# A four-layer graph network on one core: early scatter and gather blocks behind the stage ahead, edge rows of a partition side by side in DRAM, the sort's flag store in rows of 96 and 1

## The chip, the cores and the metric

The kernel runs on 1 core of one Trainium2 chip. The metric is the time of one execution on the device in microseconds (us); lower is better. Engines are named as in the profile: PE (TensorE, matrix product), DVE (VectorE), ACT (ScalarE), POOL (GpSimd) and SP (SyncE, which here only starts transfers). ACT and SP start ordinary transfers, on one DMA queue each (q10 and q1); POOL starts the indirect ones (gather and scatter by a table of row numbers), on q0. All queues are served by the same 16 DMA engines.

## The reference, cut to what matters

100000 nodes with 64 features and 50000 edges `src -> dst` (sorted by `dst`, whose density falls with the node number; `src` is uniform). Four layers run one after another, each added to its input and normalised:

```python
x = layernorm(x + mlp(segment_sum/max/mean(edge_attr, src)))          # layer 0
x = layernorm(x + mean_k relu(A relu(A x W0 + root0) W1 + root1))     # layer 1, A = D^-1/2 w D^-1/2, sums by dst
x = layernorm(x + segment_sum(w * x[dst], src) @ W.T + b)             # layer 2
x = layernorm(x + segment_sum(norm * (x @ W)[dst], src) + b)          # layer 3
```

All is float32. What costs time is that rows are gathered from node tables by edge, summed over runs of equal keys, and scattered back to node tables.

## The kernel before

The edges are padded to 50176 and cut into NB = 98 blocks of 512, each held as 4 columns (TB) of 128 partitions. A table of 128 row numbers is what one indirect DMA of POOL takes, so a pass over all edges is 98 x 4 = 392 such instructions. The program is a list of stages; a stage is one block of code for each engine, and all engines meet at a barrier before the next one (`b.clear()`). In order, with the names that rows show:

- sort stage: edges sorted by `src`, 128 x 512 keys on DVE. ACT copies the edges' own data into `joined` and stores it as `e_rows`; SP fills the node table m0. At the end ACT stores the 0/1 flags of equal neighbours, 97 rows of 512 (L1465), and waits for it. (All of setup and an unsorted-input branch run ahead of it.)
- totals stage: counts and inverse roots per edge, mostly DVE; POOL has nothing to do.
- mlp stage (`edge_mlp_phase`): POOL gathers `e_rows` by sorted position into `mlp_got` (392 gathers, a ring of 4 blocks, and 12 other indirect DMAs for the degree table `nd`); DVE scans sums and maxima and does a part of the `nd` work in each block (NODE_STEP), PE multiplies, ACT stores `mlp_rows` and, behind each store, 256 KB of a constant fill of table m1. The last step is the store of `nd` from 125 partitions.
- l0 stage (`first_norm_phase`): SP loads the 98 blocks of `mlp_rows` back into a ring `l_staged` of 4, POOL scatters each with 4 indirect DMAs into m0, and counts in `landed` the blocks that have arrived. ACT loads 60 chunks of 1664 nodes of x and m0; before it loads a chunk of m0 it waits (`hold_scattered`) for as many landed blocks as the table `blocks` says for that chunk. PE adds, DVE and ACT normalise, ACT stores x1.
- p1 stage (`message_phase`): POOL gathers x1 by edge; sums over runs of `dst` go to `sums1`, the gathered rows to `x1_edges`; ACT also fills the second half of m1.
- conv stage (`conv_phase`): POOL gathers `sums1` (392), SP loads `x1_edges`, DVE scales, multiplies by factors, scans, and writes `conv_stage` (a ring of 2), which ACT stores as `conv_rows`.
- l1 stage (`root_norm_phase`): as l0, with `conv_rows` into m1, blocks and chunks taken from the last to the first, and more DVE work per chunk; writes x2.
- p3 stage (as p1, from x2, with `pairs` as a second output and half of the fill of m23), norm stage (`norm_message_phase`: gathers `sums2`, stores to `pairs`, the other half of the fill) and t stage (`two_norms_phase`: scatters `pairs` into m23, both last norms, writes the output).

A gather of the stage after next reads what the stage ahead computed, by edge, in any order, so p1, conv, p3 and norm can only start when the stage ahead has landed whole. A scatter stage reads the blocks of the stage ahead in their own order.

Edge blocks go to DRAM and back by this view (L2054): row `i p` of a block is partition p, column i.

```python
sp.dma_start(staged[:, s], rows[blk * TB * P:(blk + 1) * TB * P, :].rearrange("(i p) c -> p i c", p=P)
```

POOL ends the mlp, conv and norm stages with a wait for its own gathers, and starts the next stage with the first scatter once SP has staged block 0.

## Time and profile before

| what | value |
| --- | --- |
| median of 3 runs | 4722.6 us (4721.01 to 4727.16) |
| profiled execution, its own time | 4721.23 us |
| its span, first to last instruction | 4719.2 us |
| POOL busy | 3218.5 us, 68% |
| DVE busy | 2843.0 us, 60% |
| PE busy | 2468.1 us, 52% |
| ACT busy | 871.8 us, 18% |
| bytes moved | 837.03 MB, mean 177 GB/s |

Busy time is that of the engine's own instructions; the about 0.3 us between two indirect DMAs of POOL is listed as idle time "issue", though POOL cannot use it for anything else. The times are those of one execution; start times are counted from its first instruction. In a timeline row the columns are start, duration, engine, line and tiles, and in brackets the idle time ahead of it and what ended it; an engine's name with a q (SPq, ACTq) is the start of a transfer, not its end. A row of engines in a stretch gives its bounds and length in us, the busy us (and instructions) of PE, PEld, DVE, ACT and POOL, the granted clock of PE, the busy share of the 16 DMA engines and GB/s. A row of waits gives us in total, number of waits and the longest.

### The profile page before, as it was taken

The page shows a single profiled execution, that of the slowest core. Times are in us where ns is not written, and L with a number is a line of the kernel's source. Part 1 is how long each engine was busy: PE and PEld are TensorE (multiplying, and loading weights), DVE is VectorE, ACT ScalarE, POOL GpSimd, SP SyncE. Part 2 cuts the span into 40 slices and gives each one's busy share as a digit, 9 for nine tenths or more (in the row PEclk, how much of TensorE's full clock was granted, in tenths as well). Part 3 has the DMA queues.
Part 4 walks back from the last instruction along what each step waited for, and adds up shares of the span by engine and source line. Part 5 has one row for each costly group of instructions (what it writes and reads, how often), then busy time and mean ns, then how long its engine had stood idle before and what let it go on. Part 6 is the DMA issues. An engine that isn't in the chain of part 4 may idle for free. (4 is left out here: it accounts for less than half of the span.)

```text
span 4719.2 us, 49161 instructions
## 1 busy us (share of the span) xinstructions
PE 2468.1 (52%) x8374; PEld 1606.5 (34%) x8374; DVE 2843.0 (60%) x5023; ACT 871.8 (18%) x2123; POOL 3218.5 (68%) x3177
## 2 busy tenths in 40 slices
PE   1148777455543333456565656645554554645554
PEld 0025455222221111244444444434443443422222
DVE  5879689344544444456567898944443665636566
ACT  1013333111110000122223333300000111112222
POOL 1047777677767777677766777467776777767775
PEclk9985555676765555677887777755555555566777
DMA  5525555566655655688887888657776899968887
GB/s 165 194 54 130 121 134 124 145 199 195 201 175 142 153 151 153 126 135 144 139 148 238 278 273 264 212 144 175 177 175 138 149 147 138 158 201 286 283 285 244
DMA packets 984375, 837.03 MB, mean 177 GB/s; under 512 B 611332, under 2 KB 777198, under 8 KB 983497
## 3 DMA queue, kind: packets, MB, share of 16 engines
q10 hardware_dynamic: 560330, 520.79, 34.8%
q0 software_dynamic: 101504, 110.91, 18.3%
q1 hardware_dynamic: 322428, 204.11, 16.3%
q8 instruction: 36, 0.59, 0.1%
q14 instruction: 77, 0.63, 0.0%
HBM read 452.12 MB, written 399.28 MB: 180 GB/s over the span
## 5 line engine op out<-in xcount | busy, mean ns | idle before, releaser
L1681 POOL DMA_INDIRECT p_got<-x,p_get x784 | 788.9, 1006 | 327.5 <-issue 218.5
L1023 POOL DMA_INDIRECT mlp_got<-e_rows,from_i x392 | 403.2, 1029 | 320.6 <-issue 316.4
L1735 PE MATMUL p_turned<-ident,p_msg 128*64 128x128 f32 x784 | 203.3, 415 | 582.9 <-DVE p_msg L1774 582.9
L2068 POOL DMA_INDIRECT m<-l_staged,S_put_i_table x392 | 405.4, 1034 | 145.3 <-issue 111.5
L2068 POOL DMA_INDIRECT m<-l_staged,D_put_i_table x392 | 400.7, 1022 | 150.5 <-issue 112.7
L1869 POOL DMA_INDIRECT conv_pair<-sums,conv_get x392 | 394.0, 1005 | 158.1 <-issue 114.3
L2068 POOL DMA_INDIRECT m<-t_staged,S_put_i_table x392 | 403.3, 1029 | 144.4 <-issue 108.5
L2493 POOL DMA_INDIRECT n_got<-sums,n_get x392 | 396.6, 1012 | 139.5 <-issue 117.0
L2174 PE MATMUL l_root_ps<-root,l_xt 128*128 128x256 f32 (+1 forms) x846 | 300.4, 523 | 209.9 <-DVE l_pre L2195 209.9
L1735 PEld LDWEIGHTS p_turned<-ident,p_msg 128*64 128x64 f32 x784 | 105.1, 158 | 630.2 <-issue 490.7
L2174 PEld LDWEIGHTS l_root_ps<-root,l_xt 128*128 128x128 f32 (+1 forms) x846 | 217.9, 272 | 296.1 <-issue 241.5
L2353 PE MATMUL l_both<-l_x,ident 128*128 128x512 f32 (+1 forms) x242 | 167.4, 786 | 266.4 <-DMA l_m<-m 238.2
L2687 PE MATMUL t_both<-t_x,ident 128*128 128x512 f32 (+1 forms) x242 | 173.3, 813 | 248.0 <-DMA t_m<-m 230.7
L2561 PE MATMUL n_res<-l3w,n_tot 64*128 64x64 f32 x784 | 189.9, 421 | 210.8 <-DVE n_tot L2611 210.8
L2561 PEld LDWEIGHTS n_res<-l3w,n_tot 64*128 64x128 f32 x784 | 174.2, 325 | 252.2 <-issue 219.2
L1706 ACT ACTIVATE p_feats<-p_got 128x256 f32<-128x256 f32 x196 | 81.6, 416 | 964.5 <-DMA p_got<-x,p_get 964.5
L1785 DVE TENSOR_TENSOR_SCAN p_tot<-p_flags,p_tot,p_turned 64x512 f32<-64x512 f32 x196 | 248.3, 1267 | 0.1
L2364 DVE TENSOR_REDUCE l_stat<-l_both 128x13 f32<-128x832 f32 (+1 forms) x61 | 61.9, 1015 | 285.2 <-PE l_both L2353 285.2
L2004 DVE SCALAR_TENSOR_TENSOR conv_stage<-conv_res,D_root_table,root_b 128x128 f32<-128x128 f32 x392 | 109.8, 343 | 181.6 <-DMA conv_rows<-conv_stage 180.6
L1083 PEld LDWEIGHTS mlp_res<-w,mlp_hid 128*128 128x128 f32 x784 | 182.2, 320 | 95.7 <-issue 95.7
L1765 DVE TENSOR_SCALAR S_end_root_table<-p_got 128x4 f32 (+1 forms) x98 | 18.4, 188 | 309.4 <-DMA p_got<-x,p_get 309.4
L1940 PE MATMUL conv_pt<-ident,conv_pair 128*128 128x128 f32 x392 | 82.1, 346 | 227.9 <-DVE conv_pair L1974 227.9
(411 smaller groups left out, 5953.8 us busy)
## 6 DMA issues: line engine op xcount, KB each, us to landing
m<-fill ACTq DMA_DIRECT2D x390, 256.0 KB
l_m<-m ACTq DMA_DIRECT2D x60, 832.0 KB
t_m<-m ACTq DMA_DIRECT2D x60, 832.0 KB
x<-l_row ACTq DMA_DIRECT2D x60, 442.0 KB
l_x<-x ACTq DMA_DIRECT2D x60, 442.0 KB
m<-fill_m SPq DMA_DIRECT2D x60, 429.0 KB
l_m<-m ACTq DMA_DIRECT2D x60, 429.0 KB
x<-l_row ACTq DMA_DIRECT2D x60, 429.0 KB
```

What stands on the lines that cost most here:

```text
L1023: nc.gpsimd.indirect_dma_start(got[:, q, i, :], None, rows[:, :], bass.IndirectOffsetOnAxis(ap=from_i[:, at:at + 1], axis=0), bounds_check ...
L1083: ins = nc.tensor.matmul(res[:, s, i * D:(i + 1) * D], hid[:, s, i * P:(i + 1) * P], g.w2[:, :], start=True, stop=True)
L1681: nc.gpsimd.indirect_dma_start(got[:, q, i, :], None, table[:, :], bass.IndirectOffsetOnAxis(ap=get[:, at:at + 1], axis=0), bounds_check=l ...
L1735: ins = nc.tensor.transpose(turned[:, s, i * P:(i + 1) * P], msg[:, s, i, :], g.ident[:, :])
L1785: nc.vector.tensor_tensor_scan(tot[:, s, :], flags[:, s, :], turned[:, s, :], tot[:, 1 - s, TB * P - 1:TB * P], ALU.mult, ALU.add).then_in ...
L1869: nc.gpsimd.indirect_dma_start(pair[:, q, i, 0:D], None, table[:, :], bass.IndirectOffsetOnAxis(ap=get[:, at:at + 1], axis=0), bounds_chec ...
L2068: nc.gpsimd.indirect_dma_start(table[:, :], bass.IndirectOffsetOnAxis(ap=o.put_i[:, at:at + 1], axis=0), staged[:, s, i, :], None, bounds_ ...
L2174: ins = nc.tensor.matmul(root_ps[0:p, i * 2 * D:(i + m) * 2 * D], xt[0:m * D, s % 2, i // 2 * p:(i // 2 + 1) * p], g.root1[0:m * D, 0:m * ...
L2353: ins = nc.tensor.matmul(both[0:p, s, a * D:e * D], g.ident[0:p, 0:p], part[0:p, s, a:e, 0:D], start=start, stop=not start)
L2493: nc.gpsimd.indirect_dma_start(got[:, q, i, :], None, sums[:, :], bass.IndirectOffsetOnAxis(ap=get[:, at:at + 1], axis=0), bounds_check=li ...
L2561: ins = nc.tensor.matmul(res[:, s, i * D:(i + 1) * D], tot[:, s, i * P:(i + 1) * P], weight[:, :], start=True, stop=True)
L2687: ins = nc.tensor.matmul(both[0:p, s, a * D:e * D], g.ident[0:p, 0:p], part[0:p, s, a:e, 0:D], start=start, stop=not start)
```

## The change

The change has seven parts.

1. The view of edge rows in DRAM becomes `(p i) c`: a partition's four rows of a block stand side by side, in `mlp_rows`, `x1_edges`, `sums1`, `conv_rows`, `x2_edges`, `sums2` and `pairs`. The four rows of a partition become one run of 1 to 2 KB where they were four of 256 to 512 bytes (the stores into half of `pairs` stay four runs of 256 bytes). The table `place` gives the row at which an edge now stands.
2. `FirstGathers`: the first AHEAD = 3 blocks of mlp gathers (12 instructions) are issued in the totals stage, and the ring `mlp_got` has 8 blocks for 4. The positions of the 12 node-table DMAs move by 3 blocks (ROW_AT, PIECES_AT, GOT_AT).
3. `Scatter`: the first EARLY = 4 blocks of each scatter (16 instructions) are issued by POOL at the end of the mlp, conv and norm stages, where it waited for its gathers before; SP stages them there, behind its last loads, and two blocks more.
4. In the D order (l1) the early blocks are the tenth to thirteenth from the end (LATE = 9), and the count that a chunk waits for becomes min(c + 4, max(c, 13)) for c.
5. Both halves of the fill of m1 go to the mlp stage, behind each store of `mlp_rows`; the halves of m23 go to p1 and p3. The norm stage has no fill left. ACT's and SP's code of the mlp stage is written out (`straight`) where it was a loop.
6. The sort's flag store of 97 rows becomes one of 96 and one of 1.
7. `joined` is stored in 8 pieces for 4, through a ring of half the size.

```diff
-    def wait_for(n):
-        pool.wait_ge(sent[n % RING], 16 * TB * (n // RING + 1))
-        pool.sem_inc(landed, 1)
-    for n in range(NB):
...
+EARLY = 4
+LATE = 9
+class Scatter:
...
+    def stage(self, sp, n):
+        s, blk = n % RING, self.o.block_at(n)
+        if n >= RING:
+            sp.wait_ge(self.sent[s], 16 * TB * (n // RING))
+        sp.dma_start(self.staged[:, s], self.rows[blk * TB * P:(blk + 1) * TB * P, :].rearrange("(p i) c -> p i c", p=P)
+                     ).then_inc(self.staged_in[s], 16)
...
+    def begin(self, nc, pool):
+        limit = pool.to_reg(N - 1)
+        for n in range(EARLY):
+            self.scatter(nc, pool, limit, n)
+
+    def go_on(self, nc, pool):
+        limit = pool.to_reg(N - 1)
+        for n in range(EARLY, NB):
+            self.scatter(nc, pool, limit, n)
+            for k in range(n - 1) if n == EARLY else (n - 2,):
+                self.land(pool, k)
...
@@ totals_phase
+                    for blk in range(AHEAD):
+                        first.gather(nc, limit, blk)
@@ edge_mlp_phase
-ROW_AT, PIECES_AT, GOT_AT = 12, 42, 55
+ROW_AT, PIECES_AT, GOT_AT = 15, 45, 58
...
-                for q in range(4):
-                    pool.wait_ge(got_in[q], 16 * TB * quads_seen(q))
+                early.begin(nc, pool)
...
+                for n in range(EARLY):
+                    sp.wait_ge(sent[n % 2], 16 * (n // 2 + 1))
+                    early.stage(sp, n)
                 sp.wait_ge(t.table_ready, 1)
                 sp.dma_start(table.rearrange("(p n) c -> p n c", p=ND_P), g.fill_nd[:, :, :]).then_inc(t.stored, 16)
+                for n in range(EARLY, EARLY + 2):
+                    sp.wait_ge(sent[n % 2], 16 * (n // 2 + 1))
+                    early.stage(sp, n)
...
-                    fill_rows(act, fill, blk, filled)
+                    for fill in fills:
+                        fill_rows(act, fill, blk, filled)
@@ sort_phase
-                act.dma_start(o.flags[1:(NB - 1) * wide + 1].rearrange("(r n) -> r n", n=wide), same[0:NB - 1, :]
-                              ).then_inc(stored, 16)
+                for a, e in ((0, 96), (96, NB - 1)):
+                    act.dma_start(o.flags[a * wide + 1:e * wide + 1].rearrange("(r n) -> r n", n=wide), same[a:e, :]
+                                  ).then_inc(stored, 16)
@@ message_phase, conv_phase, norm_message_phase
-                    return dram[bass.ds(blk * (TB * P), TB * P), :].rearrange("(i p) c -> p i c", p=P)
+                    return dram[bass.ds(blk * (TB * P), TB * P), :].rearrange("(p i) c -> p i c", p=P)
```

Two places show what moves on the engines. The first is POOL's own order from the end of the sort stage to the start of the l0 stage. Each UNCONDITIONAL_BRANCH is the end or start of a stage; m0 is the node table of l0, `deg_row_of`, `packed` and `deg_got` belong to the `nd` table. Before:

```order
L1414 UNCONDITIONAL_BRANCH
L165 ISA x2
L986 UNCONDITIONAL_BRANCH
L1023 DMA mlp_got<-e_rows,from_i 128x34 x48
L996 DMA deg_row_of<-deg_put_rows,deg_row_at 125x512
...
L1010 DMA deg_got<-packed,deg_at 125x2400
L1023 DMA mlp_got<-e_rows,from_i 128x34 x172
L985 UNCONDITIONAL_BRANCH
L165 ISA
L2339 UNCONDITIONAL_BRANCH
L2068 DMA m0<-l0_staged,S_put_i_table 100000x66 x392
```

And of the change:

```order
L815 UNCONDITIONAL_BRANCH
L974 DMA mlp_got<-e_rows,from_i 128x34 x12
L813 UNCONDITIONAL_BRANCH
L165 ISA
L1022 UNCONDITIONAL_BRANCH
L974 DMA mlp_got<-e_rows,from_i 128x34 x48
...
L974 DMA mlp_got<-e_rows,from_i 128x34 x160
L2118 DMA m0<-l0_staged,S_put_i_table 100000x66 x16
L1021 UNCONDITIONAL_BRANCH
L165 ISA
L2399 UNCONDITIONAL_BRANCH
L2118 DMA m0<-l0_staged,S_put_i_table 100000x66 x376
```

12 gathers have moved ahead of the mlp stage's barrier and 16 scatters ahead of the l0 stage's; the total of each kind is the same. The conv and norm stages end in the same way, with 16 scatters ahead of the barrier and 376 behind it.

The second place is SP at the end of the conv stage. There L1885 (before) and L1923 (after) load `x1_edges`, L758 and L768 a row of factors for each block. Before:

```order
L1885 DMA conv_pair<-x1_edges 128x4x64
L758 DMA conv_factors<-D_factors_dram 128x512 x2
L1858 UNCONDITIONAL_BRANCH
L2145 UNCONDITIONAL_BRANCH
L2051 DMA l1_staged<-conv_rows 128x4x128 x98
```

And of the change:

```order
L1923 DMA conv_pair<-x1_edges 128x4x64
L768 DMA conv_factors<-D_factors_dram 128x512 x2
L2110 DMA l1_staged<-conv_rows 128x512 x6
L1897 UNCONDITIONAL_BRANCH
L2209 UNCONDITIONAL_BRANCH
L2110 DMA l1_staged<-conv_rows 128x512 x92
```

Six of the 98 staging loads now stand ahead of the barrier, and behind the last load of factors, which SP starts only when DVE has multiplied block 95 (of 0 to 97). The destination of a load of 128x4x128 has become 128x512, one run for each partition.

## Rows read from the trace of the kernel before

**Rows 1.** the page of the profile: span, and busy time by engine
```profile
span 4719.2 us, 49161 instructions
...
PE 2468.1 (52%) x8374; PEld 1606.5 (34%) x8374; DVE 2843.0 (60%) x5023; ACT 871.8 (18%) x2123; POOL 3218.5 (68%) x3177
...
```

**Rows 2.** POOL's gathers of the conv stage: busy, mean ns, idle ahead and what ended it
```profile
...
L1869 POOL DMA_INDIRECT conv_pair<-sums,conv_get x392 | 394.0, 1005 | 158.1 <-issue 114.3 <-PE conv_pt L1940 31.7 <-DVE conv_get L1963 12.1
...
```

**Rows 3.** first and last start (us) of POOL's groups, by tile
```profile
L1023 POOL DMA_INDIRECT mlp_got<-e_rows,from_i x392: 992/997/1904, 290.9 to 829.0; - x196
...
L1869 POOL DMA_INDIRECT conv_pair<-sums,conv_get x392: 991/997/1272, 1932.0 to 2471.0; - x196
...
L2493 POOL DMA_INDIRECT n_got<-sums,n_get x392: 991/997/1252, 3616.5 to 4135.5; - x196
...
L2068 POOL DMA_INDIRECT m<-t_staged,S_put_i_table x392: 977/982/1825, 4161.7 to 4683.2; - x196
```

**Rows 4.** timeline of the sort's end, the totals stage and the mlp stage's start
```profile
...
259.36 0.50 ACTq L1465 DMA_DIRECT2D S_flags_dram<-sort_same  x1
...
262.63 0.21 DVE L1631 TENSOR_SCALAR S_blocks<-sort_many_ps 1x61 int32<-1x61 f32 x1
271.42 0.34 SPq L806 DMA_DIRECT2D S_tot_flags<-S_flags_dram  x1
...
290.91 1.20 POOL L1023 DMA_INDIRECT mlp_got<-e_rows,from_i  x1 [201.45 <-issue]
...
```

**Rows 5.** DMA queue q10 from 259 to 272 us: packets, MB, share of 16 engines
```profile
...
q10 hardware_dynamic: 102, 0.20, 4.8%
...
```

**Rows 6.** engines in stretches: two of mlp, then conv, l1 and norm stages
```profile
...
470.00:650.00 180.00, 127.21 (x433) 86.26 (x430) 118.14 (x145) 54.78 (x182) 139.14 (x135) 0.55 0.53 127
650.00:830.00 180.00, 140.43 (x475) 93.42 (x476) 170.36 (x187) 62.74 (x208) 138.84 (x136) 0.57 0.56 126
1932.00:2471.00 539.00, 314.83 (x1392) 216.99 (x1391) 309.63 (x645) 118.36 (x189) 393.00 (x391) 0.80 0.85 137
2555.00:3022.00 467.00, 301.12 (x1050) 221.25 (x1050) 422.06 (x550) 162.83 (x349) 360.05 (x352) 0.76 0.83 268
3616.00:4136.00 520.00, 275.19 (x1124) 216.03 (x1124) 319.80 (x757) 60.64 (x193) 396.10 (x392) 0.50 0.87 142
...
```

**Rows 7.** timeline of the mlp stage's end and the l0 stage's start
```profile
...
828.98 0.99 POOL L1023 DMA_INDIRECT mlp_got<-e_rows,from_i  x1 [0.30 <-issue]
...
833.90 0.28 SPq L1045 DMA_DIRECT2D nd<-fill_nd  x1
...
856.15 1.03 POOL L2068 DMA_INDIRECT m<-l_staged,S_put_i_table  x1 [26.18 <-DMA l_staged<-mlp_rows]
...
```

**Rows 8.** who waited for whom in the conv stage: us, waits, longest wait
```profile
...
DVE conv_stage L2004 <- DMA conv_rows<-conv_stage: 175.8, 67, 8.1
...
```

**Rows 9.** DMA queues in the conv stage: packets, MB, share of 16 engines
```profile
...
q0 software_dynamic: 12458, 12.79, 44.9%
...
q10 hardware_dynamic: 46978, 23.33, 14.4%
...
```

**Rows 10.** timeline of the conv stage's end and the l1 stage's start
```profile
...
2480.07 3.67 SPq L758 DMA_DIRECT2D conv_factors<-D_factors_dram  x2
...
2503.42 1.02 POOL L2068 DMA_INDIRECT m<-l_staged,D_put_i_table  x1 [31.42 <-DMA l_staged<-conv_rows]
...
2520.91 1.23 DVE L2189 TENSOR_TENSOR l_root_ps<-l_root_ps,l_m 128x1024 f32<-128x1024 f32 x1 [25.46 <-DMA l_m<-m]
...
```

**Rows 11.** who VectorE waited for in the l1 stage
```profile
...
DVE l_root_ps L2189 <- DMA l_m<-m: 56.7, 33, 25.5
...
```

**Rows 12.** timeline of the norm stage's end and the t stage's start
```profile
...
4144.60 1.26 DVE L2611 TENSOR_TENSOR_SCAN n_tot<-n_flags,n_tot,n_turned 64x512 f32<-64x512 f32 x1
...
4156.82 16.52 SPq L2051 DMA_DIRECT2D t_staged<-pairs  x6
...
4161.71 1.02 POOL L2068 DMA_INDIRECT m<-t_staged,S_put_i_table  x1 [25.24 <-DMA t_staged<-pairs]
...
```

More of the change, by code:

```diff
@@ L1808, in _, with conv_phase @@
                 quads(dve, (0, messages), (1, scan), (2, finish))
-def conv_phase(b, g, o, rows, table, out):
+def conv_phase(b, g, o, rows, table, out, early):
     nc = b.nc
@@ L1892, in _ @@
                 quads(sp, (0, load), (1, load_rows))
+                for n in range(EARLY + 2):
+                    if n < EARLY:
+                        sp.wait_ge(sent[o.block_at(n) % 2], 16 * (o.block_at(n) // 2 + 1))
+                    else:
+                        for s in range(2):
+                            sp.wait_ge(sent[s], 16 * TURNS)
+                    early.stage(sp, n)
             @block.scalar
@@ L2082, in hold_scattered, with root_norm_phase @@
     eng.sem_inc(tick, 1)
-def root_norm_phase(b, g, o, x, rows, msgs, out):
+def root_norm_phase(b, g, o, x, early, msgs, out):
     nc = b.nc
@@ L2146, in _ @@
             def _(sp):
-                stage_rows(sp, g, o, rows, staged, staged_in, sent)
+                early.stage_rest(sp)
             @block.gpsimd
             def _(pool):
-                scatter_rows(nc, pool, o, msgs, staged, staged_in, sent, landed)
+                early.go_on(nc, pool)
             @block.tensor
@@ L2336, in _ @@
             def _(sp):
-                stage_rows(sp, g, o, rows, staged, staged_in, sent)
+                early.stage_rest(sp)
             @block.gpsimd
             def _(pool):
-                scatter_rows(nc, pool, o, msgs, staged, staged_in, sent, landed)
+                early.go_on(nc, pool)
             @block.tensor
@@ L2434, in _, with norm_message_phase @@
                     act.wait_ge(stored[s], 16 * (CHUNKS // RING + (s == CHUNKS % RING)))
-def norm_message_phase(b, g, o, rows, sums, weight, bias, out, fill):
+def norm_message_phase(b, g, o, rows, sums, weight, bias, out, early):
     nc = b.nc
@@ L2513, in _ @@
                 quads(sp, (0, load), (2, load_flags))
+                for n in range(EARLY + 2):
+                    sp.wait_ge(sent[n % 2], 16 * (n // 2 + 1))
+                    early.stage(sp, n)
             @block.scalar
@@ L2630, in _, with two_norms_phase @@
                 quads(dve, (3, messages), (1, add), (2, variance), (4, scan), (5, finish))
-def two_norms_phase(b, g, o, x, rows, msgs, out):
+def two_norms_phase(b, g, o, x, early, msgs, out):
     nc = b.nc
@@ L2669, in _ @@
             def _(sp):
-                stage_rows(sp, g, o, rows, staged, staged_in, sent)
+                early.stage_rest(sp)
             @block.gpsimd
             def _(pool):
-                scatter_rows(nc, pool, o, msgs, staged, staged_in, sent, landed)
+                early.go_on(nc, pool)
             @block.tensor
```

200 lines of the change are left out of this document (108 added, 92 removed).

## Prediction

> **What bounds the kernel now.** I read the page first, for which engine is long; then the first and last start of POOL's indirect DMAs stage by stage; then the timelines of the places where one stage hands over to the next; then the waits and the DMA queues inside the stages; and last the busy time in stretches, for what lies beside POOL.
>
> The page says POOL is busy for 68% of the span, the most of all engines, and DVE for 60% [rows 1]. POOL's work is eight passes over the edges, each of 392 indirect DMAs. In the conv stage one takes 1.005 us, and 114.3 us of "issue" over 392 of them add 0.29 us each [rows 2]: 1.30 us an instruction, 508 us a pass. From the starts the passes last 538.1 us (mlp, with 12 node DMAs in it), 539.0 (conv), 519.0 (norm) and 521.5 (t, 1.334 us for each of 391 intervals) [rows 3]. So POOL runs nearly back to back inside a stage, and is what sets its length. Between two stages it stands still: 26.18 us ahead of l0's scatters, 31.42 ahead of l1's, 25.24 ahead of t's, each time ended by the first staging load [rows 7, 10, 12]. Ahead of the mlp gathers it has done nothing for 201.45 us [rows 4]. A gain can come from three places only: POOL's start, the idle time at the joints, and what a pass has above 508 us.
>
> The exception is l1. From 2555 to 3022 DVE is busy for 422.06 of 467 us, 90%, POOL for 360.05 [rows 6]. There DVE sets the end, and scatters done early are worth only what they bring forward DVE's first chunk.
>
> The sum is made against the profiled execution's own 4721.2 us (span 4719.2 [rows 1]); the median of the runs shown is 1.4 us higher.
>
> **The change, part by part.**
>
> *The flag store.* Its packets run at 4.8% of 16 engines over 13 us, 10.0 us of packet time for 102 packets, 98 ns each [rows 5]. It starts at 259.36, and the next stage starts at 271.42 [rows 4]: as long as 97 packets of 2 KB take one behind the other on a single engine (9.5 us), plus some 2 us. By these rows alone 96 rows could be anything from still serial to spread over all 16 (0.6 us). By the Trainium skill, "DMA: Bandwidth & Descriptors", section "Why a DMA increments its semaphore by 16 and not by 1", the number of engines is the largest up to 16 that divides the slowest dimension: 1 for 97, 16 for 96; the single file of the trace agrees with its first half, and no run shown here has the second. What ends DVE's work in this stage is at 262.84 (262.63 + 0.21), so at most 8.6 us are to be had. I take −7 (0 to −8): two microseconds for a small store after 259.4 end beside DVE's last conversion. This part is all on the path.
>
> *Twelve gathers early.* The totals stage starts at 271.42 and the mlp gathers at 290.91 [rows 4]. POOL has 19.5 us there, and 12 gathers of 1.30 us need 15.6. They leave a pass shorter by 15.6 us, if mlp follows at POOL's pace. DVE is what could hinder: it is busy for 118.14 of 180 us in the middle and for 170.36 of 180 at the end, with the node work [rows 6]. The ring of 8 blocks lets POOL run ahead of it; the node work is moved 3 blocks later, so about 5 us may be lost at the end. −15 (−10 to −16).
>
> *Mlp into l0.* Last gather at 828.98, first scatter at 856.15, 27.2 us later [rows 7]. The fifth block's scatter is then 16 × 1.334 = 21.3 us further, at +48.5. Now POOL issues 16 scatters right behind the gathers, once SP has staged them, done at about +22.6. The barrier hangs on SP too: the `nd` store starts at +4.9 [rows 7], and now stands behind four staging loads, each of which waits for a store of `mlp_rows`. I estimate its start at +13 and, from the 22 us that it and the barrier take now before the first staged block (less 5 for the load), its end at +24 to +30. The fifth block then starts at +27: −21 (−12 to −23). What is late next is x and m0 of the first chunk, which need the same landed blocks as before, now there earlier.
>
> *Conv, the layout.* DVE waits 67 times, 175.8 us in all, for `conv_rows` to have left the ring of two [rows 8], and POOL's loss has its end there: 31.7 us on PE's `conv_pt`, 12.1 on `conv_get` [rows 2]. A block's store is 512 packets of 512 bytes. ACT's queue takes 14.4% × 16 × 539 / 46978 = 26 ns for a packet, so the store itself needs 0.85 us over 16 engines; the gather queue's packets take 44.9% × 16 × 539 / 12458 = 311 ns [rows 9]. A store that waits up to 8.1 us [rows 8] is not short of bandwidth but stands between gather packets, and a quarter as many packets have a quarter as many turns to wait for. The pass can fall from 539.0 to 508: 0 to −31. I take −25. For this speaks, by the Trainium skill, the same page, section "Queues, rings and completion order", that an engine goes round its queues packet by packet. Against it stands the same page's "Specifications", which puts the size for full rate at 512 B: these packets have that already, and by it this term would be 0.
>
> *Conv into l1.* Last gather at 2471.0; SP's last factor load waits until 2483.74 (2480.07 + 3.67), first scatter 2503.42, DVE's first chunk 2520.91 [rows 10]. SP stages the early blocks behind that factor load. If conv follows POOL more closely, it stands at about +6 in place of +12.7; a staging load takes 4.9 us until its scatter (4156.82 to 4161.71 [rows 12]), so early scatters run from +11 to +32, the phase starts at about +33, and DVE needs blocks behind the early ones, 17.5 us after the start as now. +50.5 against +49.9 now: 0 (+7 if the drain is not shortened, −3).
>
> *In l1.* DVE waits 33 times for `l_m`, 56.7 us, of which 25.5 is the first [rows 11]; 31.2 us remain, where the DMA share is 0.83 [rows 6]. Fewer staging packets ease it: −7 (0 to −31), nearer to 0, since these loads are large themselves and a scatter's packets stay.
>
> *Norm.* Its pass has 519.0 − 508 = 11 us to lose; the fill (half of m23) is gone from it and its loads are in runs of 1 KB, at a DMA share of 0.87 [rows 6]. −5 (0 to −10).
>
> *Norm into t.* Last gather at 4135.5 [rows 3]; DVE's scan of an odd late block ends at 4145.86, first scatter 4161.71, fifth block 21.3 later at +47.5 [rows 12]. Now SP waits for that scan's block (+10.4) before staging, 4.9 us later the first early scatter, +15.3, so the fifth block at +37. −11 (−5 to −15).
>
> *The rest.* The fill that goes to mlp is 25.7 MB more beside a DMA share of 0.53 to 0.57 [rows 6]: hidden, priced below as a rival. The p stages, l0 behind its start, t behind its start, and `joined` in 8 pieces: 0, the same work at POOL's pace (p1 and p3 may give 0 to −4 each, left out).
>
> **Sum:** −7 −15 −21 −25 +0 −7 −5 −11 = −91. 4721.2 − 91 + 1.4 = 4631.6; I say 4630 us, 2.0% less.
>
> **Rivals.**
> (1) The forecast, 0.54. Its own range is 4605 to 4655, from half the bounds of each term.
> (2) Packet size does nothing at 512 B, 0.20. Conv, norm and l1 stay (+37), and the drain in front of l1 stays long while the early scatters sit in it (some +5): about 4670. For it: the store's own packet time is only 0.85 us of the some 6 it takes. The page named beside the conv term has this rule.
> (3) It does more, 0.13. The 31 us of l1's waits go and conv and norm run at the bare 1.30 us: −24 −6 −5 more, 4595. For it: DMA shares of 0.83 to 0.87 in all three [rows 6].
> (4) Early blocks only hold the barrier longer, 0.07: SP's staging loads wait for the last stores, and joints at l0 and t give nothing (+32): 4662. Against it: POOL's idle time ends on a staging load, which now comes ahead.
> (5) Slower, 0.04. In mlp ACT's queue carries a second 256 KB of fill ahead of each `mlp_rows` store of the next block. That is 128 packets × 98 ns / 16 = 0.78 us a block (98 ns from [rows 5]); if POOL had to wait for all of it, 98 × 0.78 = 77 us, 4707. It decides from 0.95 us a block, 117 ns a packet, which a busier engine could well give: a block of mlp has 5.49 us (538.1/98), and 0.53 of the engines' time is taken. Against it: DVE is idle for a third of the middle stretch, so a later store has room in most blocks. The last 0.02 is for a gain and a loss that cancel.
>
> **Numbers.** The range runs from (3) to (2), 4590 to 4672, and leaves out the outer part of each and (5), under 2 in 10. Within 0.2%, 9.4 us, a measurement of this kernel tells nothing from no change. Faster by more: (1) to (4) but for a few hundredths, 0.93; same 0.03; slower 0.04.
>
> **What would show it.** First mlp gather at about 265; last one at about 806. POOL's first scatter a few us behind its last gather in mlp, conv and norm, then 16 of them, a short idle stretch, then the fifth block at about +27 in l0 and +37 in t. First to last conv gather about 514, DVE's wait for `conv_rows` well under 50 us. DVE's first chunk in l1 about 50 us behind the last conv gather. If the conv pass stays at 539, (2) holds; if mlp's pass is over 560, (5). The forecast is wrong above all if the stores are late for another reason than their number of packets.

## The result, and where it came from

The changed kernel takes 4688.74 us (median of 3 runs, 4679.09 to 4690.38), 0.9921 of the kernel before with a 95% interval of 0.9897 to 0.9944. That is faster, by 34 us between the two medians, or 0.8%; the forecast had 92 and a range that ended at 4672. The profiled execution took 4688.74 us, its span is 4686.4. One execution of the last but one kernel below, with the factors made by PE, was a slow one (5320.15 us, the others 4625.83 to 4646.5) and is left out of its ratio.

The page of the changed kernel answers to [rows 1]: the engines' busy times hardly moved, so what was won is idle time.

```profile
PE 2461.4 (53%) x8374; PEld 1603.7 (34%) x8374; DVE 2841.0 (61%) x5026; ACT 872.6 (19%) x2135; POOL 3208.2 (68%) x3178
```

The start and end of each POOL pass are the ruler for all that follows. Group by tile, first and last start, as in [rows 3], and then a table of the differences.

```profile
L974 POOL DMA_INDIRECT mlp_got<-e_rows,from_i x392: 992/997/1872, 265.5 to 807.4; - x196
...
L1908 POOL DMA_INDIRECT conv_pair<-sums,conv_get x392: 991/997/1246, 1896.4 to 2439.8; - x196
...
L2552 POOL DMA_INDIRECT n_got<-sums,n_get x392: 992/997/1245, 3594.6 to 4110.9; - x196
...
L2118 POOL DMA_INDIRECT m<-t_staged,S_put_i_table x392: 977/982/1832, 4124.2 to 4650.8; - x196
```

| up to | before | changed | moved, all | moved here | forecast here |
| --- | --- | --- | --- | --- | --- |
| first mlp gather | 290.9 | 265.5 | -25.4 | | |
| last mlp gather | 829.0 | 807.4 | -21.6 | -21.6 | -22 |
| last l0 scatter | 1378.8 | 1346.8 | -32.0 | -10.4 | -21 |
| first conv gather | 1932.0 | 1896.4 | -35.6 | -3.6 | 0 |
| last conv gather | 2471.0 | 2439.8 | -31.2 | +4.4 | -25 |
| DVE's first chunk of l1 | 2520.9 | 2505.5 | -15.4 | +15.8 | 0 |
| DVE's last chunk of l1 | 3075.5 | 3053.8 | -21.7 | -6.3 | -7 |
| first norm gather | 3616.5 | 3594.6 | -21.9 | -0.2 | 0 |
| last norm gather | 4135.5 | 4110.9 | -24.6 | -2.7 | -5 |
| last t scatter | 4683.2 | 4650.8 | -32.4 | -7.8 | -11 |

Three rows hold nearly all of the miss: conv (29 us off), the joint ahead of l1 (16) and l0 (11). The first 22 us came as forecast. In the timeline of the sort's end ([rows 4] before), DVE's last conversion is followed by the next stage after 1.1 us, and POOL gathers while the totals are made:

```profile
263.37 0.21 DVE L1670 TENSOR_SCALAR S_blocks<-sort_many_ps 1x61 int32<-1x61 f32 x1
264.63 0.34 SPq L823 DMA_DIRECT2D S_tot_flags<-S_flags_dram  x1
...
265.48 1.20 POOL L974 DMA_INDIRECT mlp_got<-e_rows,from_i  x1 [175.30 <-issue]
...
280.88 0.99 POOL L974 DMA_INDIRECT mlp_got<-e_rows,from_i  x1 [0.30 <-issue]
...
285.75 0.99 POOL L974 DMA_INDIRECT mlp_got<-e_rows,from_i  x1 [3.88 <-issue]
```

Twelve gathers run from 265.48; the thirteenth starts at 285.75, behind the barrier, 3.88 us after the twelfth has ended. The mlp pass, 541.9 us from first to last gather, is the old 538.1 plus this pause: the second fill made the pass no longer, though the DMA share rose to 0.60 (first row of the windows below).

The prediction could not tell from its rows whether 96 rows of flags would spread over the engines. They do. DMA share in 40 slices from 259 to 262 us, and ACT's queue in it:

```profile
DMA  0000000000000000000000000098994959743000
...
q10 hardware_dynamic: 116, 0.20, 22.7%
```

A packet takes 22.7% x 16 x 3 / 116 = 94 ns, as before (98), but nearly all of them fall into eleven slices, 0.8 us, where the 97 rows took some 10 us one behind the other.

**The joints.** Timeline of POOL and SP from the end of mlp to l0 ([rows 7] before):

```profile
809.53 1.03 POOL L2118 DMA_INDIRECT m<-l_staged,S_put_i_table  x1 [1.15 <-DMA l_staged<-mlp_rows]
...
828.90 0.98 POOL L2118 DMA_INDIRECT m<-l_staged,S_put_i_table  x1 [0.30 <-issue]
841.16 0.98 POOL L2118 DMA_INDIRECT m<-l_staged,S_put_i_table  x1 [11.29 <-issue]
...
822.43 0.29 SPq L1079 DMA_DIRECT2D nd<-fill_nd  x1
```

POOL goes from gather to scatter with 1.15 us between, and ends the 16 at 829.88. Then it stands for 11.29 us. Timelines of the other two joints ([rows 10, 12] before); the rows of SP show what stood ahead of its staging:

```profile
2449.01 4.02 SPq L768 DMA_DIRECT2D conv_factors<-D_factors_dram  x2
...
2453.08 54.33 SPq L2110 DMA_DIRECT2D l_staged<-conv_rows  x11
...
2458.43 1.02 POOL L2118 DMA_INDIRECT m<-l_staged,D_put_i_table  x1 [17.67 <-DMA l_staged<-conv_rows]
...
2477.78 0.98 POOL L2118 DMA_INDIRECT m<-l_staged,D_put_i_table  x1 [0.30 <-issue]
...
2488.27 0.98 POOL L2118 DMA_INDIRECT m<-l_staged,D_put_i_table  x1 [9.50 <-POOLq L167]
...
2505.47 1.23 DVE L2253 TENSOR_TENSOR l_root_ps<-l_root_ps,l_m 128x1024 f32<-128x1024 f32 x1 [36.74 <-DMA l_m<-m]
```

```profile
4111.00 9.27 SPq L768 DMA_DIRECT2D n_flags<-S_flags_dram  x3
...
4120.31 33.74 SPq L2110 DMA_DIRECT2D t_staged<-pairs  x8
...
4124.21 1.02 POOL L2118 DMA_INDIRECT m<-t_staged,S_put_i_table  x1 [12.33 <-DMA t_staged<-pairs]
...
4143.55 0.98 POOL L2118 DMA_INDIRECT m<-t_staged,S_put_i_table  x1 [0.30 <-issue]
...
4154.00 0.98 POOL L2118 DMA_INDIRECT m<-t_staged,S_put_i_table  x1 [9.47 <-POOLq L167]
```

In both, SP starts a pair or three of row loads (a block of factors in conv, of flags in norm) that each wait for DVE, until 13.3 and 9.4 us after the last gather, and the staging loads wait behind them. The first early scatter comes 18.6 us after the last gather in conv, 13.3 in norm. Behind the sixteenth, POOL is idle for 9.5 us in both, released by its own sequencer (POOLq). In this time no DMA packet moves; the 16 DMA engines from 2480 to 2487 us:

```profile
DMA packets 0, 0.00 MB, mean 0 GB/s; under 512 B 0, under 2 KB 0, under 8 KB 0
```

**Conv.** Waits in the conv stage ([rows 8] before):

```profile
DVE conv_stage L2049 <- DMA conv_rows<-conv_stage: 177.4, 77, 6.9
...
POOL conv_pair L1908 <- PE conv_pt L1985: 39.1, 18, 5.6
```

DMA queues in it: packets, MB, share of 16 engines ([rows 9] before):

```profile
q0 software_dynamic: 12459, 12.79, 51.1%
...
q10 hardware_dynamic: 12816, 23.34, 11.2%
```

Windows of mlp, conv and norm ([rows 6] before, columns as there):

```profile
650.00:807.00 157.00, 127.75 (x413) 84.45 (x413) 148.71 (x163) 54.25 (x180) 121.35 (x118) 0.52 0.60 177
1896.00:2440.00 544.00, 317.94 (x1398) 216.99 (x1397) 310.14 (x646) 118.73 (x189) 390.73 (x392) 0.79 0.87 136
3594.00:4111.00 517.00, 274.63 (x1124) 216.01 (x1124) 318.27 (x758) 60.62 (x193) 397.30 (x392) 0.50 0.55 97
```

DVE still waits 177.4 us for the stores and POOL 39.1 us for PE's transposes. ACT's queue has a quarter of the packets, but one now takes 11.2% x 16 x 544 / 12816 = 76 ns (26 before), and a packet of the gather queue 51.1% x 16 x 544 / 12459 = 357 ns (311 before). The share of busy DMA engines rose from 0.85 to 0.87. In norm it fell from 0.87 to 0.55, as the fill left; that pass won only 2.7 us, though its share before had been above conv's. The x1_edges loads of conv, on SP's queue, got no longer packets from the new view: `conv_pair` holds them as half of its columns, and from 1950 to 2350 us that queue has 47155 packets for 47011 before.

### The profile page after: what moved, and what is told of

The parts are those of the page before. It is cut to its first block and busy times, and to the rows that moved or that the text cites. A ratio compares the mean times of both kernels' runs of the same rounds, so it can differ in the third digit from the quotient of the medians.

```text
span 4686.4 us, 47749 instructions
## 1 busy us (share of the span) xinstructions
PE 2461.4 (53%) x8374; PEld 1603.7 (34%) x8374; DVE 2841.0 (61%) x5026; ACT 872.6 (19%) x2135; POOL 3208.2 (68%) x3178
## 5 line engine op out<-in xcount | busy, mean ns | idle before, releaser
L1111 PE MATMUL mlp_hidden<-mlp_cat,w 96*128 96x512 f32 x196 | 188.6, 1065 | 41.2 <-DVE mlp_cat L1367 40.7
```

Source lines behind the costliest of these rows:

```text
L1111: nc.tensor.matmul(hidden[:, s, :], g.w1[:, :], cat[:, s, :], start=True, stop=True).then_inc(hidden_ready, 1)
```

## The experiments

Twelve kernels ran. They ran in four groups, each on another chip, and each ratio is to the kernel before on the same chip; the kernel before itself took 4734.5 us (median) in the first group, 4717.9 in the second, 4768.5 in the third and 4768.4 in the fourth, so ratios of one group are the ones to compare. "Fifth block" is the start of POOL's seventeenth scatter of a stage, counted from the last gather ahead of it; 33.8, 48.5 and 43.1 us in l0, l1 and t in the changed kernel, 47.8, 53.1 and 46.8 before.

### First group: four single questions

**A ring of four for conv's stores.**

```diff
-        stage = b.sb("conv_stage", [P, 2, TB, W2], F32, c)
+        stage = b.sb("conv_stage", [P, 4, TB, W2], F32, c)
-                    if had(blk):
-                        dve.wait_ge(sent[s], 16 * times(q, turn))
+                    if had(blk, 4):
+                        dve.wait_ge(sent[q], 16 * turn)
```

> The changed kernel, with conv_stage as a ring of 4 blocks in place of 2 (four sent semaphores with it). Theory A (the store of conv_rows is late by a fixed delay and not by its number of packets, and DVE's wait for the ring of 2 is what POOL's 39.1 us on conv_pt come from): DVE's wait for conv_rows (177.4 us) falls under 40 us, the conv pass (543.4 us from first to last gather) to 508 to 515, the whole to about 4658. Theory B (DVE's wait on the ring is only slack; POOL waits because gathers or x1_edges loads land late): DVE's wait moves to another tile, the pass stays within 5 us of 543, the whole at 4685 to 4690.

Measured 0.9914 (0.9895 to 0.9933); the conv pass took 553.5 us. Waits in the conv stage of this kernel:

```profile
DVE conv_pair L2018 <- DMA conv_pair<-sums,conv_get: 114.2, 55, 5.2
...
POOL conv_pair L1908 <- PE conv_pt L1984: 49.5, 23, 7.9
...
DVE conv_hid L2028 <- DMA conv_factors<-D_factors_dram: 46.1, 21, 6.4
```

The wait for the stores is gone, and what replaced it is a wait for gathers to land (114.2 us for 36.1) and one for the factors to land (46.1 us, new). It has moved to whatever the DMA engines bring. The number of buffers was not the limit; theory B holds, though the pass is 10 us longer than it had. The next kernel, which changes nothing inside the conv pass, took 554.0 us for it, so these 10 us can't be put down to the ring.

**No early blocks between conv and l1.**

```diff
-LATE = 9
+LATE = 0
@@ conv_phase
-                early.begin(nc, pool)
-                for n in range(EARLY + 2):
...
-                    early.stage(sp, n)
@@ root_norm_phase
-                early.stage_rest(sp)
+                for n in range(NB):
+                    early.stage(sp, n)
+                early.begin(nc, pool)
                 early.go_on(nc, pool)
```

> The changed kernel, but no early blocks between conv and l1: SP stages and POOL scatters all 98 blocks in the l1 stage, from the last to the first, and a chunk waits for its own count as before the change. Theory A (the early scatters held the barrier and took the place of the blocks that the first chunk needs): DVE's first chunk comes some 50 us after the last conv gather in place of 65.7, the l1 stage is as long, the whole is 4670 to 4675. Theory B (the first chunk was late for another reason, the new layout or SP's loads): it stays at about +65, the whole at 4685 to 4690.

Measured 0.9863 (0.9846 to 0.9880), with the next kernel the lowest of this group, though its conv pass was as long as the ring's (554.0 us). The last conv gather started at 2448.1, and DVE's first chunk in the timeline is

```profile
2496.71 1.23 DVE L2247 TENSOR_TENSOR l_root_ps<-l_root_ps,l_m 128x1024 f32<-128x1024 f32 x1 [24.94 <-DMA l_m<-m]
```

48.6 us later, where the changed kernel has 65.7. The l1 stage is as long (547.6 us from first to last chunk, 548.3 there). Theory A: the early blocks cost l1 17 us.

**No drain of GpSimd at the end of mlp, conv and norm.**

```diff
-        with nc.Block() as block:
+        with nc.Block(no_gpsimd_drain=True) as block:
```

> The changed kernel, with the blocks of the mlp, conv and norm stages ended without GpSimd's drain. In the changed kernel 8.7 us pass between POOL's last early scatter and the first instruction behind the barrier in l1 and t, 10.5 in l0, though no packets move in that time. Theory A (POOL's drain behind scatters takes it): the gap falls to about 3 us in t and l1, l0 shows what the nd store alone asks for (6 to 10), the fifth block comes 6 us sooner in each, DVE's first chunk in l1 too; the whole is 12 to 18 us less, about 4673. Theory B (the barrier, the clearing of semaphores or the start of the next stage's code on POOL takes it): the gaps stay at 8.7 us and the whole at 4685 to 4690.

Measured 0.9871 (0.9853 to 0.9889). POOL's scatter behind the barrier in t, in the timeline:

```profile
4136.54 0.98 POOL L2118 DMA_INDIRECT m<-t_staged,S_put_i_table  x1 [1.35 <-POOLq L167]
```

1.35 us of idle time for 9.47. The fifth block comes at +35.3 in t (43.1), +41.0 in l1 (48.5), +30.5 in l0 (33.8), and DVE's first chunk of l1 at +59.3 (65.7). Theory A. In l0 only 3.3 us came, because that barrier waits for more than POOL. SP's waits there (806 to 838 us):

```profile
SPq L1079 <- DVE fill_nd L1326: 14.1, 1, 14.1
SPq L1021 <- DMA nd<-fill_nd: 8.0, 1, 8.0
SPq L1021 <- PEq L1021: 3.3, 1, 3.3
```

SP waits for DVE's last piece of node work before it can start the `nd` store, then 8.0 us for this store, and then 3.3 us more for the other engines. From 834 to 836 us SP's queue has no packet left and ACT's still has 29, and ACT ends its stage with a wait for all its fills: the last to land are ACT's stores and fills of the last blocks. It was so in the kernel before, too, where SP waited 7.8 us for the `nd` store and then 7.9 us for the others. Which share the second fill has in this was not tested. It also follows that the expectation above is wrong for l0 in saying that no packets move in the gap: they move there until 835 us.

**The old layout in the changed kernel.**

```diff
-.rearrange("(p i) c -> p i c", p=P)
+.rearrange("(i p) c -> p i c", p=P)
-                nc.vector.tensor_copy(g.place[:, :], place_i[:, :])
+                nc.vector.tensor_copy(g.place[:, :], pos_i[:, :])
```

> The changed kernel with the rows of a block in DRAM as before the change (row i p is partition p, column i, in all seven tables), all else as changed. Theory A (the layout gives nothing where POOL's pass is the bound, and the conv pass was 4.4 us longer for it or for chance): conv pass 539 to 543, DVE's wait for conv_rows 176, l1's DVE time (548.3 from first to last chunk) back to about 554, norm 516 to 519; the whole 4690 to 4697. Theory B (the layout gives some tens of us that other parts took away again): conv pass over 555, the whole 4710 or more.

Measured 0.9898 (0.9879 to 0.9917); conv pass 541.1 us, norm 516.2, l1's chunks 548.5. Without the new layout nothing is lost: theory A, but with l1 not back at 554, so its shorter time was not the layout's in this run either. DMA queues from 1950 to 2350 us, this kernel, then the changed one:

```profile
q0 software_dynamic: 9167, 9.41, 48.6%
...
q10 hardware_dynamic: 37365, 18.56, 15.5%
```

```profile
q0 software_dynamic: 9171, 9.40, 53.4%
...
q10 hardware_dynamic: 10080, 18.35, 11.9%
```

### Second group: is conv short of DMA time, and what does SP's queue cost

**The changed kernel once more.** The kernel is the same.

> The changed kernel itself, beside the next ones on the same chip, since the kernel before took 4734.5 us in the last runs against 4722.6 in the first. Every theory: 0.990 to 0.994 of the kernel before. The layout does harm if the kernel with the old layout (0.9898) stands clearly below this one; it does nothing if both lie within 0.2%.

Measured 0.9929 (0.9907 to 0.9952), conv pass 543.4 us, DVE's first chunk of l1 at +69.0 (65.7 in the first trace), the other joints and passes within 2 us of the first trace.

**Conv without its factor loads.**

```diff
-                    load_row(sp, o.factors, factors, factors_in, blk, s)
+                    if isinstance(blk, int) and blk < 2:
+                        load_row(sp, o.factors, factors, factors_in, blk, s)
-                    dve.wait_ge(factors_in[s], 16 * (times(q, turn) + 1))
+                    dve.wait_ge(factors_in[s], 16)
```

> The changed kernel, but the conv stage loads a row of factors (256 KB to all partitions) only for its first two blocks and multiplies all others by those, so conv_rows and all behind them hold other numbers; the waits are otherwise the same. Theory A (the 16 DMA engines are what the conv pass waits for: a DMA share of 0.85 to 0.9, and the gathers' own packets grow slower as other packets grow longer): a third of the bytes gone, the share falls under 0.8, the time of a gather packet falls from 374 ns towards the 311 of before or less, DVE's wait for conv_rows falls by half or more, and the pass from 543.4 to 508 to 520. Theory B (POOL's loss of 35 us comes from the length of the chain DVE, PE, ACT for each block): the pass stays at 535 to 545 though the share falls.

One execution, 4647.16 us, beside 4687.7 for the changed kernel. POOL's gathers by tile:

```profile
L1908 POOL DMA_INDIRECT conv_pair<-sums,conv_get x392: 992/997/1232, 1896.4 to 2407.2; - x196
```

DMA queues from 1950 to 2350 us:

```profile
q0 software_dynamic: 9783, 10.04, 30.1%
q10 hardware_dynamic: 10944, 19.93, 13.1%
```

The pass is 510.8 us, 32.6 less, within 3 us of what 392 gathers back to back need. The DMA share in this stretch is 0.54 for 0.90, a gather packet takes 30.1% x 16 x 400 / 9783 = 197 ns for 373, and DVE's waits for the stores are no longer among the twelve largest. Theory A: the conv pass waits for DMA engine time. That leaving out these loads freed SP's queue rather than the DMA engines is not what the rows say: neither the changed kernel nor the ring of four has a wait for an x1_edges load, which stands behind them in that queue. What is shown is that 98 loads of 256 KB make the difference; which property of them (bytes, 128 packets of 2 KB each, or that all 128 read the same row) was not separated.

**SP's early staging two blocks sooner.**

```diff
-                quads(sp, (0, load), (2, load_flags))
-                for n in range(EARLY + 2):
+                def stage_early(blk, q, turn):
+                    if isinstance(blk, int) and blk == 96:
+                        for n in range(EARLY):
+                            sp.wait_ge(sent[n % 2], 16 * (n // 2 + 1))
+                            early.stage(sp, n)
+                quads(sp, (0, stage_early), (0, load), (2, load_flags))
+                for n in range(EARLY, EARLY + 2):
```

> The changed kernel, but SP starts the four early staging loads of l1 and t two blocks sooner, ahead of its last loads of x1_edges and factors in conv and of features and flags in norm, in place of behind them. Theory A (the early scatters came 18.6 and 13.3 us after the last gather because SP stood in its own queue behind loads that wait for DVE): the first scatter is 1 to 5 us after the last gather, everything behind it in t comes 11 us sooner (fifth block +32 for +43.1), the phase and DVE's first chunk of l1 14 us sooner (+52 for +65.7); the whole is 22 to 26 us less than the changed kernel, 0.987 of before. Theory B (the blocks are not in DRAM yet, or the barrier waits for other engines): the first scatter comes no more than 3 us sooner, the whole stays within 5 us.

Measured 0.9885 (0.9863 to 0.9907), 24 us under the changed kernel beside it (4663.65 for 4687.7). In t the first scatter stands 1.3 us behind the last gather and the fifth block at +31.2; in l1 they stand at +10.3 and +40.2, DVE's first chunk at +57.0 for 69.0 beside it. Theory A, with two half-misses in l1: I had 1 to 5 us for the first scatter, and it is 10.3, and +52 for the first chunk.

**Three edits to the joints together.**

```diff
-ROW_AT, PIECES_AT, GOT_AT = 15, 45, 58
+ROW_AT, PIECES_AT, GOT_AT = 12, 42, 55
```

and the two edits above.

> Three edits to the changed kernel together: SP's early staging loads ahead of its last loads, no drain of GpSimd at the end of mlp, conv and norm, and the node-table positions in mlp back at 12, 42 and 55. Theory A (queue, drain and the late nd store are what the joints lost, and they add): the fifth block starts at +26 in l0 (33.8 in the changed kernel) and +26 to +28 in t (43.1), DVE's first chunk in l1 at +46 to +48 (65.7); the whole is 40 to 44 us less than the changed kernel, 0.983 of before. Theory B (they hide each other, or the barrier then waits for the last stores of ACT): joints no better than the best single edit, the whole 25 to 30 us less.

Measured 0.9868 (0.9846 to 0.9890), 30 us under the changed kernel where I had 40 to 44. The joints did what theory A says: fifth block +25.0 in l0 and +23.4 in t, DVE's first chunk +48.5. The total is theory B's 25 to 30 us, though, for the mlp pass grew to 550.6 us (540.4 beside it); the +25.0 of l0 counts from a last gather that came 10 us later. The positions of the node work thus can't go back for nothing. POOL's waits in mlp have one new row,

```profile
POOL deg_row_of L1032 <- DVE deg_row_at L1247: 4.6, 1, 4.6
```

4.6 us for a table that DVE had not made yet. The other 5 us of the longer pass I can't place.

### Third and fourth group: what is left when the joints are mended

**Early staging ahead and no drain, positions as changed.** Then **the same with the old layout**, and **the same with the factors spread by PE**:

```diff
-                    load_row(sp, o.factors, factors, factors_in, blk, s)
+                    nc.tensor.matmul(factors[:, 0, :], g.ident[0:NB, blk:blk + 1].broadcast_to([NB, P]), fac_rows[:, :],
+                                     start=True, stop=True).then_inc(factors_ready, 1)
-                    nc.scalar.activation(pre[:, s, :], pre[:, s, :], ACT.Relu, bias=g.conv_b[:, 0:1])
+                    nc.scalar.activation(hid[:, s, :], pre[:, s, :], ACT.Relu, bias=g.conv_b[:, 0:1])
```

> The changed kernel with SP's early staging ahead of its last loads and without GpSimd's drain at the end of mlp, conv and norm; the node-table positions stay as changed, since moving them back made the mlp pass 10 us longer (550.6 for 540.4). Theory A (queue and drain add, and the mlp pass goes back to 541): mlp pass 541, fifth block of l0 at +30, fifth block of t at +23 to +24, DVE's first chunk in l1 at +48 to +49; the whole 0.984 of before, some 4 us under the kernel with all three edits. Theory B (the longer mlp pass was chance): pass 550, the whole as that kernel, 0.987.

> The same as the run beside it (early staging ahead, no drain), with the old layout of the rows. Theory A (the layout shortens no stage: it makes fewer packets of more time each, and DMA time is what conv waits for): both within 0.2% of each other, the old layout's conv pass 2 to 5 us shorter, its t stage 4 us longer, a gather packet of conv at 340 ns for some 380. Theory B (the layout gives the 25 us that the prediction had for conv, hidden by something the joints now free): the old layout is 0.4% or more slower.

> The same again with the new layout, and the factors of the conv stage spread to 128 partitions by PE (a float32 product of a column of the identity with the rows already in SBUF, into PSUM) in place of 98 loads of 256 KB; ACT then writes its relu to SBUF, and factors and flags have one PSUM bank each where flags had two. Theory A (the conv pass waits for DMA time): the DMA share of conv falls from 0.90 to about 0.55, the pass to 509 to 515 as with the factors left out, the whole 30 us under the run beside it, 0.978 of before. Theory B (PE, with 1.2 us more a block and single buffers, becomes what the pass waits for): the pass stays over 530.

| kernel | ratio (95%) | conv pass | fifth block in l0, t | first chunk of l1 |
| --- | --- | --- | --- | --- |
| ahead, no drain | 0.9808 (0.9794 to 0.9821) | 563.3 | +30.9, +23.4 | +51.6 |
| the same, old layout | 0.9796 (0.9780 to 0.9812) | 568.9 | +32.8, +23.3 | +52.6 |
| the same, factors by PE | 0.9718 (0.9700 to 0.9736) | 519.3 | +32.2, +23.3 | +50.6 |

The mlp pass of the first is 542.0 us again (theory A), its first chunk of l1 came 3 us later than I had (+51.6 for +48 to +49), and the whole was less than the 0.984 I had. The two layouts can't be told apart (0.9808 and 0.9796, intervals that overlap); against theory A's detail the old layout's conv pass is not shorter here (568.9 for 563.3), so between layouts neither sign is shown. The store of `conv_rows` itself, with KB and median us from its start to its landing, in the new layout (1891 to 2454 us) and in the old (1894 to 2463 us), says the same: merging its packets did not land it sooner.

```profile
conv_rows<-conv_stage ACTq DMA_DIRECT2D x89, 256.0 KB, 7.9
```

```profile
conv_rows<-conv_stage ACTq DMA_DIRECT2D x90, 256.0 KB, 7.6
```

Queues of conv, 1950 to 2350 us, in this group, new layout, old layout, factors by PE:

```profile
q0 software_dynamic: 8854, 9.08, 55.7%
...
q10 hardware_dynamic: 9718, 17.69, 11.5%
```

```profile
q0 software_dynamic: 8770, 9.00, 48.9%
...
q10 hardware_dynamic: 35217, 17.49, 14.6%
```

```profile
q0 software_dynamic: 9616, 9.88, 42.8%
q10 hardware_dynamic: 10515, 19.14, 12.6%
q1 hardware_dynamic: 38544, 9.57, 10.6%
```

A packet of ACT's queue takes 76 ns in the first and 27 in the second, one of the gather queue 403 and 357: 3.6 times fewer packets, each nearly three times as long, and the gathers' own slower by 46 ns. With the factors made by PE the DMA share of this stretch falls from 0.91 to 0.66 (theory A had 0.55) and the conv pass by 44 us, to 519.3 where theory A had 509 to 515.

**The last one without early blocks ahead of l1** (edit as in the second kernel of the first group).

> The kernel with the factors spread by PE, early staging ahead in norm and no drain (0.9718 of before), but without early blocks between conv and l1: all 98 are staged and scattered in the l1 stage, last to first. Theory A (l1 is bound by DVE, whose first chunk waits for blocks scattered behind the barrier either way, so early blocks are worth nothing there even with SP's queue and the drain mended): DVE's first chunk at +47 to +50 for +50.6, conv pass 519 and l1's length 548 as there, the whole within 0.2% of 0.9718. Theory B (the head start of 16 scatters is worth something later in l1): DVE's time in l1 is 5 us or more longer and the whole 0.2% or more slower.

Measured 0.9709 (0.9692 to 0.9725), 4627.07 us beside 4768.43. Conv pass 517.7, DVE's first chunk at +52.5 and last 546.8 us later. Theory A; the chunk's +52.5 lies outside my +47 to +50. Early blocks ahead of l1 are worth nothing even when they cost nothing. This and the kernel before it are the fastest of all, 2.8 to 2.9% under the kernel before and some 2% under the changed one by their ratios.

## Why the prediction was wrong

**The flag store and twelve gathers: right.** DVE's last instruction of the sort ends at 263.58 and the next stage starts at 264.63; it was 262.84 and 271.42. The mlp pass ends 21.6 us sooner for 22 forecast, and the fill in mlp was hidden, as the sum had it; the rival of a slowed mlp stage did not come. The −7 for the flag store rested on 96 rows spreading over the engines, and they did.

**Conv: the step that failed.** It was the −25 us, reasoned from "the store itself needs 0.85 us over 16 engines", so "a store that waits up to 8.1 us is not short of bandwidth", and fewer packets would have fewer turns to wait for. The packets did fall to a quarter. But a packet of ACT's queue went from 26 to 76 ns and a gather's from 311 to 357, and the DMA share did not fall. The stage was short of DMA engine time all along, as the leave-out of the factors shows (510.8 us). The share of 0.85 in [rows 6] was a hint that I used for the third rival only, but no proof: norm had 0.87 in the same rows, and when its share fell to 0.55 its pass won 2.7 us. A share counts the recorded time of packets, and with it what they wait; l1 moved 268 GB/s at 0.83 where conv moved 137 at 0.85. So "the store itself needs 0.85 us" was no measure of what it asks of the engines either. The ring of 4 shows that DVE's 175.8 us at the store were where the shortage was felt, not its cause. The second rival, that packet size does nothing from 512 B on, described conv rightly and gave 4670; for the joint ahead of l1 it had some +5, a third of what came. The Trainium skill, "DMA: Bandwidth & Descriptors", section "Specifications", has this size as the one for full rate, and conv agrees with it at 541.1 us (old layout) to 543.4 (new). The section "Queues, rings and completion order" of the same page of the Trainium skill may well tell how the engines choose, but a packet in that section is a group of some 9 to 17 descriptors, where a packet of the profile here is one run of 512 B or 2 KB, and the conclusion I drew, fewer turns and so an earlier landing, no run bore out (7.9 us to landing for 7.6). The second rival was too lightly weighed at 0.20. The range that I gave the forecast by itself, 4605 to 4655, is also not what half the bounds of each term give, which is about 4609 to 4667; the result lies outside either.

**Conv into l1: a mis-sized term with two causes.** Forecast 0, or +7 if that tail stayed; measured +15.8. The tail of conv (the prediction's "drain") was not shortened. The first scatter came at +18.6 for +11, since SP's last factor load was as late as before (+13.3 with its issue, +12.7 before). And I had let the phase start 1 us after POOL's last early scatter, where GpSimd's drain takes 8.7 us with no packet in flight (2478.76 to 2487.53). Staging sooner (12 us) and no drain (6.4 us) give back what these two cost: both together bring the first chunk to +48.5. That the head start itself is worth nothing there, because DVE bounds l1 and its first chunk wants blocks from behind the barrier, was forecast rightly, and the plain kernel (+48.6) and the last one show it.

**Mlp into l0: mis-sized.** The fifth block was forecast at +27 and came at +33.8; the last scatter of l0 moved 10.4 us for 21. "Its end at +24 to +30" was hung on the `nd` store and on SP's four staging loads in front of it, and I had no drain of GpSimd in it. The store started at +15.0 for +13, but because DVE's last node work, moved by 3 blocks, came so late (SP waited 14 us for it), and not because of the staging loads. Nor is it the last to land: of the 22 us that I put down to it in the kernel before, SP waited 7.8 for the store and then 7.9 for the others, whose last packets were ACT's. Without the drain the fifth block is at +30.5, the upper end of what I gave, with ACT's stores and fills the last to land. With the node work 3 blocks back it is +25.0, at the price of 10 us in mlp. About 3.6 us of the rest lies inside l0, 505.6 us from the fifth block to the last for 502.0 before; in other runs with the same l0 code it lay between 499.9 and 509.6, so it is no effect that I can name.

**Norm into t, norm, l1.** The first early scatter of t was forecast at +15.3 and came at +13.3; the fifth block at +43.1 for +37, again GpSimd's drain, and 4 us of this came back in a shorter t (496.8 us for 500.9 from the fifth block to the last). Here the layout may do something: the two kernels with the old one took 500.7 and 500.2 us, those with the new one 495.7 to 499.0 and once 500.5; no term of the forecast had it. The late fifth block is the fourth rival in part: early blocks that hold the barrier longer. It was given 0.07 and is true at all three joints to what the drain costs there (3.3 us in l0, 6 to 8 in the others). Norm gave 2.7 us for 5, l1 6.3 for 7. That l1's number fits is luck as far as is shown: its reason was fewer staging packets, yet with the old layout l1 took 548.5 us in one group and 553.6 in another (548.1 beside it), and what shortened it stays open; norm, too, was as short with the old layout (516.2). The p stages 3.6 us for 0, within what the prediction left out.

## What to carry to other kernels

Test whether a stage is short of DMA time before explaining a late store: leave a large stream of transfers out and see whether the pass shortens. The share of busy DMA engines alone does not tell (norm at 0.87 had 3 us to win, conv at 0.85 over 30). Where it is short, a wait moves to the next transfer when a buffer is added, and merged packets take longer each; what shortened the stage here was fewer transfers, by making a broadcast on PE that DMA had made. Work that is pulled ahead of a barrier gains the time by which its own engine was early, less what the barrier then costs behind it and less what the queue that feeds it holds in front; read both from the trace before sizing the gain. And where another engine bounds the next stage, only what brings forward that engine's first input counts.

## What the hardware showed that I had not expected

A block that GpSimd ends with indirect scatters holds all engines for 8.8 and 8.7 us behind the last one (2478.76 to 2487.53 and 4144.53 to 4153.25), with no packet in flight from 2480 to 2487; without its drain the next scatter follows after 1.35 us. What this time depends on was not tested. Behind gathers into SBUF the same barrier took at most 2.7 us (POOL's last ended at 281.87, the stage began at 284.54), where DVE's last instruction had ended at 283.24.

A gather packet's recorded time in conv depends on what else the engines do: 197 ns at a DMA share of 0.54, 285 at 0.66, 311 at 0.85, 373 at 0.90, 403 at 0.91. The share contains this time, so the two are not independent, and with the old layout it was 339 ns at 0.90. And the stage that is short of DMA time is the one that varies: the conv pass with the same loads took 541 to 554 us in the first two groups and 563 to 569 in the third, where the kernel before was also 1% slower than in the first result, while norm stayed within 514.1 to 517.5. The third group ran on another chip, and nothing here separates the chip from chance.
